# Regrouping plain fp32 matmuls in a fused vision block: joined groups in attention, one group per expert tile with the down product a tile later, and a first expert tile interleaved with the shared expert

## The chip, the cores and the metric

The kernel runs on one core of a Trainium2 chip. The time is device time in microseconds for one execution of the whole program; a comparison is made from several executions of each kernel on the same chip.

## The reference, cut to what matters

The program is one layer of a small vision transformer on 16 images of 36 tokens (576 tokens, width 256), all in fp32. Behind the patch embedding come differential attention with eight heads (so two softmaxes per head) and a feed-forward part, in which a shared expert of 704 hidden units works on every token and two of eight small experts (352 hidden units) on each.

```
x = layernorm(patches) ; x = layernorm(x @ W.T) + posemb
Q, K, V = proj(Wq), proj(Wk), proj(Wv)                  # 8 heads, 2 x 128
A1 = Q1 @ K1.T * scaling ; A2 = Q2 @ K2.T * scaling      # inside one image
O = (softmax(A1) - lam * softmax(A2)) @ V
O = O / rms(O) * rms_scale * (1 - LAMBDA_INIT)
h = layernorm(x + O @ Wo.T)
w = two largest of softmax(h @ Wg)
y = sum_e w_e * (silu(h @ W1_e) * (h @ W2_e)) @ W3_e
y = y + (silu(h @ Ws1) * (h @ Ws2)) @ Ws3
out = layernorm(h + y)
```

## The kernel before, in words

The order of the work on every engine is written out by hand, one function per engine, and engines meet at semaphores. A product of two fp32 operands is made in one of two ways. Most are **triples** (`mm3`, L417 to L420): both operands are split into a rounded high part and a remainder (type fp32r), and three products are summed. The others are **plain** fp32 matmuls: all transposes, the scores, `attend` (attention times tokens), the sums of squares, and the down product of an expert tile. In the trace a plain matmul that is not a transpose leaves two records, so six of them count as x12.

**Attention** runs over 16 units (head x half of the tokens), one per step `s`; steps 4 to 11 are a hardware loop, the others are unrolled. A step on TensorE makes the four projections of unit s+1 (`project`, 6 products each), transposes the attention of unit s-1 (`attn_transpose`), sums squares of a finished head (`square_sums`, odd steps), attends (`attend`), makes output tiles of a finished head (`output_tiles`: three in odd steps, two in even ones), scores of unit s+1 (`scores`) and values of unit s-1 (`values`). ScalarE copies the projections out of PSUM (`proj_copy`), makes the exponentials and rounds high parts; VectorE makes the row maximum (`row_max`), the sums, the remainders (`ax_lo` for the input of `values`, `o_lo` for its result) and the residual adds of output tiles (`add_tiles`); GpSimd weighs the exponentials (`weigh`).

**The feed-forward part.** TensorE makes shared chunks `up(v)` and `down(v)`, ten of twelve ahead of the experts (`EARLY`). Meanwhile GpSimd scatters the tokens' rows to slots sorted by expert. Then 16 expert tiles of 128 slots follow. A tile j needs on TensorE: `x_transposes(j)` of its rows, `expert_up(j, 0)` and `(j, 1)` (six triple products each), `hidden_transposes(j)`, `expert_down(j)`. ScalarE and VectorE make the columns' high and low parts (`columns_hi`, `columns`), silu and product (`expert_silu`, `expert_hidden`), copies of the transposed hidden units (`hidden_columns`), the split of the weights three tiles ahead, for tiles up to 15 (`weights_hi` on ScalarE, two halves of `weights_lo` on VectorE), and VectorE copies each result out of the one PSUM bank 6 (`result_rows`), from where GpSimd scatters it. The bank's hand-back is the wait in `expert_down`:

```
def expert_down(j, e):
    pe.wait_ge(e_hT, j + 1)
    ...
        pe.wait_ge(y_row, j)
    ...
        l = nc.tensor.matmul(ps[:, 6, 0:D], ehT[0:m, j % 2, c, :],
```

Between the early chunks and the first tile, `shared_rows(t)` transposes the shared result and `y_add(t)` adds it to the residual, whose banks the tiles then use.

Of the kernel before, what the change touches and what calls it, by code (L numbers as in the profile page):

```python
# [27 lines left out]
TILES = 5  # L28
# [37 lines left out]
def build(nc, x, tokw, consts, pe_tab, g2, wqk, wv, wo, ident_d, masks, wg, tri_d, route_d, s12, s3, w12, w3, wexp, out):  # L66
    ctx = ExitStack()
    with ctx:
# [355 lines left out]
        def _(pe):  # L424
# [185 lines left out]
            def step(s, it=0):  # L610
                if s + 1 < UNITS:
                    project(s + 1, it, 0)
                    project(s + 1, it, 1)
                if 1 <= s <= UNITS:
                    attn_transpose(s, it)
                if s + 1 < UNITS:
                    project(s + 1, it, 2)
# [4 lines left out]
                if 1 <= s <= UNITS:  # L622
                    attend(s - 1, it)
                if s >= 3:
                    if s % 2 == 1:
                        output_tiles((s - 3) // 2, it, (0, 1))
                    else:
                        output_tiles((s - 4) // 2, it, (3, 4))
                if s <= 2:
                    keep_busy(4, 6)  # L630
                if s >= 3 and s % 2 == 1:
                    output_tiles((s - 3) // 2, it, (2,))
                if s + 1 < UNITS:
                    scores(s + 1, it)
# [211 lines left out]
            down(EARLY - 2)  # L846
            down(EARLY - 1)
            for t in range(TILES):
                shared_rows(t)
            pe.wait_ge(owner_ready, 1)  # L850
            pe.wait_ge(ld_we, 16 * EXPERTS)
            e_next = expert_of(0)
            x_transposes(0)
            for j in range(SLOT_TILES):
                e = e_next
                expert_up(j, 0)
                if j == 0:
                    x_transposes(1)
                if j >= 1:
                    hidden_transposes(j - 1)  # L860
                expert_up(j, 1)
                if 1 <= j < SLOT_TILES - 1:
                    x_transposes(j + 1)
                if j + 1 < SLOT_TILES:
                    e_next = expert_of(j + 1)
                if j >= 1:
                    expert_down(j - 1, e_last)
                e_last = e
# [45 lines left out]
            hidden_transposes(SLOT_TILES - 1)  # L914
            up(EARLY, 0, (1,))
# [16 lines left out]
        def _(act):  # L932
# [71 lines left out]
            def step(s, it=0):  # L1004
                if s + 1 < UNITS:
                    proj_copy(s + 1, it, 0)
                    proj_copy(s + 1, it, 1)
                if 1 <= s <= UNITS:
                    attn_hi(s - 1, it)
                if s + 1 < UNITS:  # L1010
                    proj_copy(s + 1, it, 2)
                if s % 2 == 0 and s >= 1 and s + 1 < UNITS:
                    proj_copy(s + 1, it, 3)
                if 0 <= s < UNITS:
                    exponentials(s, it)
                if (s == 0 or s % 2 == 1) and s + 1 < UNITS:
                    proj_copy(s + 1, it, 3)
# [958 lines left out]
```

## Time and profile before

| | |
|---|---|
| median of three runs | 319.81 us (319.06 to 320.52) |
| profiled execution | 319.53 us, span 317.7 us |
| TensorE matmul, weight load busy | 302.4 us (95%), 289.1 us (91%) |
| VectorE, ScalarE, GpSimd busy | 221.7 us (70%), 167.0 us (53%), 152.7 us (48%) |

The span is the time from the program's first instruction to its last; the run's own time lies around it. PE is TensorE's matmul, PEld its weight load, DVE VectorE, ACT ScalarE, POOL GpSimd, SP the engine that issues most transfers. Matmuls overlap, so distances are read from start to start.

### The profile page before, as it was taken

The page shows a single profiled execution, that of the slowest core. Times are in us where ns is not written, and L with a number is a line of the kernel's source. Part 1 is how long each engine was busy: PE and PEld are TensorE (multiplying, and loading weights), DVE is VectorE, ACT ScalarE, POOL GpSimd, SP SyncE. Part 2 cuts the span into 40 slices and gives each one's busy share as a digit, 9 for nine tenths or more (in the row PEclk, how much of TensorE's full clock was granted, in tenths as well). Part 3 has the DMA queues.
Part 4 walks back from the last instruction along what each step waited for, and adds up shares of the span by engine and source line. Part 5 has one row for each costly group of instructions (what it writes and reads, how often), then busy time and mean ns, then how long its engine had stood idle before and what let it go on. Part 6 is the DMA issues. An engine that isn't in the chain of part 4 may idle for free.

```text
span 317.7 us, 6584 instructions
## 1 busy us (share of the span) xinstructions
PE 302.4 (95%) x2295; PEld 289.1 (91%) x2295; DVE 221.7 (70%) x530; ACT 167.0 (53%) x374; POOL 152.7 (48%) x167
## 2 busy tenths in 40 slices
PE   7998989999999999999999999999979999999993
PEld 7888979999999999999999999889968999999972
DVE  2987586766567665676687856688857888886225
ACT  3852647555665556554565533355526778663300
POOL 2372327756667566765664566417700442222214
PEclk9999999999999999999999999999999999999999
DMA  7921697070420704305046001003421222220052
GB/s 248 312 106 51 191 298 278 18 258 0 157 121 0 274 0 126 146 0 206 1 126 245 29 0 36 0 2 116 143 59 51 70 66 68 83 69 35 35 161 79
DMA packets 17816, 33.85 MB, mean 107 GB/s; under 512 B 2780, under 2 KB 11548, under 8 KB 16764
## 3 DMA queue, kind: packets, MB, share of 16 engines
q1 hardware_dynamic: 16572, 30.21, 29.1%
q0 software_dynamic: 1216, 3.28, 2.8%
q8 instruction: 16, 0.26, 0.3%
q14 instruction: 12, 0.10, 0.1%
HBM read 26.91 MB, written 6.57 MB: 105 GB/s over the span
## 4 chain that ended last, share of the span: by engine, by line
PE 78%; DVE 9%; DMA 4%; issue 3%; POOL 3%; ACT 1%; SPq 1%; POOLq 0%; DVEq 0%
PE ps L418 18%; PE ps L420 15%; PE ps L419 15%; PE ps L830 7%; PE ps L549 6%; PE ps L520 5%; PE ps L572 3%; PE ps L428 3%; DMA region<-in_x 2%; PE ps L819 2%; DMA ygot<-result_scratch 1%; PE ps L534 1%; PE ps L783 1%; DVE bns L1224 1%; DVE split_region L1234 1%
## 5 line engine op out<-in xcount | busy, mean ns | idle before, releaser
L1903 POOL DMA_INDIRECT result_scratch<-yrow,slot x16 | 18.5, 1155 | 54.6 <-DVE yrow L1717 54.6
L418 PE MATMUL ps<-hT,qks 128*128 128x288 f32 x128 | 39.8, 311 | 0.0
L934 ACT ACTIVATE oT<-ps,cst 128x288 fp32r<-128x288 f32 x32 | 16.0, 500 | 43.2 <-PE ps L420 43.2
L419 PE MATMUL ps<-hT,qks 128*128 128x288 f32 x128 | 37.7, 295 | 0.0
L420 PE MATMUL ps<-hT,qks 128*128 128x288 f32 x128 | 37.7, 294 | 0.0
L934 ACT ACTIVATE qkT<-ps 128x288 f32<-128x288 f32 x64 | 26.0, 410 | 20.9 <-PE ps L420 20.8
L1819 POOL TENSOR_TENSOR prob<-prob,rsum 108x648 f32<-108x648 f32 x15 | 19.1, 1270 | 35.5 <-DVE rsum L1331 35.5
L1343 DVE SCALAR_TENSOR_TENSOR hx<-ps,rinv,hx 128x256 f32<-128x256 f32 (+1 forms) x40 | 19.2, 480 | 15.4 <-PE ps L420 11.2
L1667 DVE TENSOR_TENSOR weu<-we,weu 128x704 fp32r<-128x704 f32 x32 | 27.4, 889 | 0.5
L418 PE MATMUL ps<-weu,xcol 128*128 128x352 f32 x64 | 24.9, 389 | 0.9 <-DVE xcol L1694 0.9
L1321 DVE TENSOR_REDUCE ssum<-prob 108x6 f32<-108x648 f32 x16 | 13.1, 820 | 16.4 <-ACT prob L988 16.4
L418 PE MATMUL ps<-os,oT 128*128 128x256 f32 (+1 forms) x80 | 24.5, 306 | 0.0
L418 PEld LDWEIGHTS ps<-hT,qks 128*128 128x128 f32 x128 | 24.1, 188 | 0.1
L419 PEld LDWEIGHTS ps<-hT,qks 128*128 128x128 f32 x128 | 24.1, 188 | 0.0
L420 PEld LDWEIGHTS ps<-hT,qks 128*128 128x128 f32 x128 | 24.0, 188 | 0.0
L830 PE MATMUL ps<-we,ehT 128*128 128x256 f32 (+3 forms) x96 | 23.6, 381 | 0.0
L428 PE MATMUL ps<-ones 128*128 128x128 f32 x158 | 21.9, 295 | 1.6 <-DVE mv L1205 1.6
L549 PE MATMUL ps<-aT,xg 108*128 108x108 f32 (+1 forms) x192 | 23.4, 272 | 0.0
L1777 POOL TENSOR_TENSOR qks<-qk_raw,qks 128x1024 fp32r<-128x1024 f32 (+1 forms) x8 | 21.4, 2680 | 3.9 <-ACT qks L934 3.9
L549 PEld LDWEIGHTS ps<-aT,xg 108*128 108x128 f32 (+1 forms) x192 | 23.0, 191 | 0.1
L420 PE MATMUL ps<-os,oT 128*128 128x256 f32 (+1 forms) x80 | 22.4, 280 | 0.0
L419 PE MATMUL ps<-os,oT 128*128 128x256 f32 (+1 forms) x80 | 22.4, 280 | 0.0
(203 smaller groups left out, 943.8 us busy)
## 6 DMA issues: line engine op xcount, KB each, us to landing
we<-in_wexp SPq DMA_DIRECT2D x8, 1088.0 KB, 5.4
qk_raw<-in_wqk SPq DMA_DIRECT2D x8, 512.0 KB, 6.7
slot_scratch<-zero SPq DMA_DIRECT2D x1, 2064.0 KB, 10.4
xrow<-slot_scratch SPq DMA_DIRECT2D x16, 129.0 KB, 2.1
v_raw<-in_wv SPq DMA_DIRECT2D x8, 256.0 KB, 2.9
o_raw<-in_wo SPq DMA_DIRECT2D x8, 256.0 KB, 3.0
region<-in_x SPq DMA_DIRECT2D x4, 384.0 KB, 5.8
r<-in_w SPq DMA_DIRECT2D x5, 256.0 KB, 2.8
```

What stands on the lines that cost most here:

```text
L418: nc.tensor.matmul(o, lhs[0], rhs[0], start=first, stop=False)
L419: nc.tensor.matmul(o, lhs[0], rhs[1], start=False, stop=False)
L420: return nc.tensor.matmul(o, lhs[1], rhs[0], start=False, stop=last)
L428: nc.tensor.matmul(ps[:, bank, 0:P], ones[:, :], ones[:, :], start=True, stop=True)
L549: l = nc.tensor.matmul(ps[:, k, GRP * g:GRP * g + n], xg[0:n, GRPS * (u % 2) + g, P * k:P * k + P], aT[0:n, GRP * g:GRP * g + n], start=Tr ...
L830: l = nc.tensor.matmul(ps[:, 6, 0:D], ehT[0:m, j % 2, c, :], we[0:m, part(e * EW + UPW + c * D, D)], start=c == 0, stop=c == HCH - 1)
L934: return nc.scalar.activation(o, i, ACT.Copy, scale=scale)
L1343: V.scalar_tensor_tensor(h[0:n, t, :], ps[0:n, bank, 0:D], rinv[0:n, t:t + 1], h[0:n, t, :], ALU.mult, ALU.add).then_inc(dve_f, 1)
L1667: V.tensor_tensor(weu[1][:, j % W_RING, n * half:n * half + n], we[:, part(e * EW + n * half, n)], weu[0][:, j % W_RING, n * half:n * half ...
L1777: return G.tensor_tensor(o, i, hi.bitcast(F32), ALU.subtract).then_inc(done, 1)
L1819: G.tensor_tensor(prob[:], prob[:], rsum[:, :].unsqueeze(2).broadcast_to([GRP, 2 * GRPS, GRP]), ALU.mult).then_inc(weighed, 1)
L1903: G.indirect_dma_start(ys_dram, bass.IndirectOffsetOnAxis(slot[:, j:j + 1], 0), yrow[:, j % 3, :], None, bounds_check=2 * TOK + SLOTS - 1) ...
```

## The change

Nothing is computed differently; the order of instructions changes on TensorE, ScalarE and VectorE. In an attention step, projections 0 to 2 come first, the transposes and sums of squares stand together, and so do `attend` and `scores`; output tiles follow. VectorE's residual adds move behind `ax_lo` and `row_max`. ScalarE copies projection 3 after the exponentials in every step. In the expert part, `x_transposes(0)` goes ahead of the last early `down`, and `expert_up(0, ...)` among the `shared_rows`; in a tile both up products come first, then the row transposes of tile j+1, the hidden transposes of tile j-1 and the down product of tile j-2 in one place. VectorE copies results (`result_rows(j - 2)`) behind the weight halves; the last half of tile 2's weights moves behind the `y_add`s.

```
 TensorE, an attention step
                 if s + 1 < UNITS:
-                    project(s + 1, it, 0)
-                    project(s + 1, it, 1)
+                    for j in range(3):
+                        project(s + 1, it, j)
                 if 1 <= s <= UNITS:
                     attn_transpose(s, it)
-                if s + 1 < UNITS:
-                    project(s + 1, it, 2)
                 if s % 2 == 1 and s >= 3:
                     square_sums((s - 3) // 2, it)
                 if s + 1 < UNITS:
                     project(s + 1, it, 3)
                 if 1 <= s <= UNITS:
                     attend(s - 1, it)
+                if s <= 2:
+                    keep_busy(4, 6)
+                if s + 1 < UNITS:
+                    scores(s + 1, it)
                 if s >= 3:
                     if s % 2 == 1:
-                        output_tiles((s - 3) // 2, it, (0, 1))
+                        output_tiles((s - 3) // 2, it, (0, 1, 2))
                     else:
                         output_tiles((s - 4) // 2, it, (3, 4))
-                if s <= 2:
-                    keep_busy(4, 6)
-                if s >= 3 and s % 2 == 1:
-                    output_tiles((s - 3) // 2, it, (2,))
-                if s + 1 < UNITS:
-                    scores(s + 1, it)
                 if 1 <= s <= UNITS:
                     values(s - 1, it)
 TensorE, the expert tiles
             down(EARLY - 2)
+            pe.wait_ge(ld_we, 16 * EXPERTS)
+            x_transposes(0)
             down(EARLY - 1)
-            for t in range(TILES):
+            expert_up(0, 0)
+            shared_rows(0)
+            shared_rows(1)
+            expert_up(0, 1)
+            x_transposes(1)
+            for t in range(2, TILES):
                 shared_rows(t)
-            x_transposes(0)
-            for j in range(SLOT_TILES):
+            e_past, e_last, e_next = 0, 0, expert_of(1)
+            for j in range(1, SLOT_TILES):
                 e = e_next
                 expert_up(j, 0)
-                if j == 0:
-                    x_transposes(1)
-                if j >= 1:
-                    hidden_transposes(j - 1)
                 expert_up(j, 1)
-                if 1 <= j < SLOT_TILES - 1:
+                if j + 1 < SLOT_TILES:
                     x_transposes(j + 1)
+                hidden_transposes(j - 1)
...
-                if j >= 1:
-                    expert_down(j - 1, e_last)
-                e_last = e
+                if j >= 2:
+                    expert_down(j - 2, e_past)
+                e_past, e_last = e_last, e
...
             up(EARLY, 0, (0,))
             hidden_transposes(SLOT_TILES - 1)
+            expert_down(SLOT_TILES - 2, e_past)
             up(EARLY, 0, (1,))
 ScalarE, an attention step
+                    for j in range(3):
+                        proj_copy(s + 1, it, j)
                 if 1 <= s <= UNITS:
                     attn_hi(s - 1, it)
-                if s + 1 < UNITS:
-                    proj_copy(s + 1, it, 2)
-                if s % 2 == 0 and s >= 1 and s + 1 < UNITS:
-                    proj_copy(s + 1, it, 3)
                 if 0 <= s < UNITS:
                     exponentials(s, it)
-                if (s == 0 or s % 2 == 1) and s + 1 < UNITS:
+                if s + 1 < UNITS:
                     proj_copy(s + 1, it, 3)
 ScalarE, the expert tiles
+                if v == EARLY - 1:
+                    columns_hi(0)
...
                 expert_silu(j)
+                if 1 <= j < SLOT_TILES - 1:
+                    columns_hi(j + 1)
                 if j >= 1:
                     hidden_columns(j - 1)
-                if 1 <= j < SLOT_TILES - 1:
-                    columns_hi(j + 1)
 VectorE, an attention step (two of the three places of add_tiles)
                     row_sum(s, it)
-                if adding:
-                    add_tiles(hd, it, tiles[0:1])
...
                     ax_lo(s - 1, it)
                 if adding and s % 2 == 1:
-                    add_tiles(hd, it, [2])
+                    add_tiles(hd, it, tiles)
...
                     row_max(s + 1, it)
+                if adding:
+                    add_tiles(hd, it, [2] if s % 2 == 1 else tiles)
 VectorE, the expert tiles
-                if v in (2, 4, 6, 8):
+                if v in (2, 4, 6):
...
+            columns(0)
             dve.wait_ge(pe_dn, EARLY - 1)
...
-            columns(0)
             columns(1)
+            expert_hidden(0)
             for t in range(2, TILES):
                 y_add(t)
+            weights_lo(2, 2, 1)
             for j in range(SLOT_TILES):
-                expert_hidden(j)
+                if j >= 1:
+                    expert_hidden(j)
                 if 1 <= j < SLOT_TILES - 1:
                     columns(j + 1)
-                if j >= 1:
-                    result_rows(j - 1)
                 if j + W_RING < SLOT_TILES:
                     for half in range(2):
                         weights_lo(j + W_RING, e_lo, half)
...
+                if j >= 2:
+                    result_rows(j - 2)
...
+            result_rows(SLOT_TILES - 2)
             hidden(EARLY)
             result_rows(SLOT_TILES - 1)
```

The built programs show where this puts the instructions. TensorE, an even step of attention: L549 is `attend`, L520 are the scores, the triples on `os` and `oT` are output tiles (rows with + stand there now, rows with - stood there).

```order
 L549 MATMUL ps<-aT,xg 128x72
+L513 REGISTER_ALU
+L515 REGISTER_ALU
+L520 MATMUL ps<-qkT 108x108 x2
+L520 MATMUL ps<-qkT 72x72
 L600 REGISTER_ALU
 L418 MATMUL ps<-os,oT 128x256
...
 L420 MATMUL ps<-os,oT 64x256
-L513 REGISTER_ALU
-L515 REGISTER_ALU
-L520 MATMUL ps<-qkT 108x108 x2
-L520 MATMUL ps<-qkT 72x72
```

The scores moved from behind the output tiles to right behind `attend`. VectorE, an even step (step 14), before: `ssum` and `rsum` are the softmax's sums, `hx` the residual adds, `axT` is `ax_lo`, `masked` and `smax` are `row_max`, `oT` is `o_lo`.

```order
L1321 TENSOR_REDUCE ssum<-prob 108x6
L1343 SCALAR_TENSOR_TENSOR hx<-ps,rinv,hx 128x256
L1325 RECIPROCAL rsum<-ssum 108x6
L1343 SCALAR_TENSOR_TENSOR hx<-ps,rinv,hx 64x256
L1331 TENSOR_SCALAR rsum<-rsum,nlam 108x3
L1364 TENSOR_TENSOR axT<-ps,axT 128x288 x2
L1306 TENSOR_TENSOR masked<-ps,mask 108x324 x2
```

The same place after the change:

```order
L1318 TENSOR_REDUCE ssum<-prob 108x6
L1322 RECIPROCAL rsum<-ssum 108x6
L1328 TENSOR_SCALAR rsum<-rsum,nlam 108x3
L1361 TENSOR_TENSOR axT<-ps,axT 128x288 x2
L1303 TENSOR_TENSOR masked<-ps,mask 108x324 x2
L1307 TENSOR_REDUCE smax<-masked 108x6
L1340 SCALAR_TENSOR_TENSOR hx<-ps,rinv,hx 128x256
L1340 SCALAR_TENSOR_TENSOR hx<-ps,rinv,hx 64x256
```

Both adds went from ahead of the splits to behind the row maximum. VectorE, an expert tile early in the loop, before: `ehid` is `expert_hidden`, `xcol` and `slot` are `columns`, `yrow` is `result_rows`, `weu` are the weight halves.

```order
L1711 TENSOR_TENSOR ehid<-ps,esil 128x352
L1694 TENSOR_TENSOR xcol<-ps,xcol 128x256
L1697 SCALAR_TENSOR_TENSOR slot<-xrow,spare 128x1
L1717 COPY yrow<-ps 128x256
L1667 TENSOR_TENSOR weu<-we,weu 128x704 x2
```

After:

```order
L1705 TENSOR_TENSOR ehid<-ps,esil 128x352
L1687 TENSOR_TENSOR xcol<-ps,xcol 128x256
L1690 SCALAR_TENSOR_TENSOR slot<-xrow,spare 128x1
L1660 TENSOR_TENSOR weu<-we,weu 128x704 x2
L1711 COPY yrow<-ps 128x256
```

The copy of the result went behind both weight halves, and it is that of one tile earlier.

## Rows read from the trace of the kernel before

**Rows 1.** The page of the profile: busy time of each engine, share of the span, instructions.

```profile
PE 302.4 (95%) x2295; PEld 289.1 (91%) x2295; DVE 221.7 (70%) x530; ACT 167.0 (53%) x374; POOL 152.7 (48%) x167
```

**Rows 2.** TensorE in order of time, steps 7, 8 (start us, duration, engine, line, operation).

```profile
106.97 1.20 PE L520 MATMUL ps<-qkT 128*108 128x108 f32 x12
...
108.20 0.29 PE L419 MATMUL ps<-axT,vs 128*128 128x288 f32 x1
...
115.90 1.21 PE L520 MATMUL ps<-qkT 128*108 128x108 f32 x12
...
117.36 0.29 PE L419 MATMUL ps<-axT,vs 128*128 128x288 f32 x1
```

**Rows 3.** VectorE in order of time, step 8.

```profile
116.10 0.48 DVE L1343 SCALAR_TENSOR_TENSOR hx<-ps,rinv,hx 64x256 f32<-64x256 f32 x1
...
116.63 0.81 DVE L1364 TENSOR_TENSOR axT<-ps,axT 128x288 fp32r<-128x288 f32 x2
```

**Rows 4.** TensorE in order of time, step 7: first two products behind attend.

```profile
104.62 0.36 PE L418 MATMUL ps<-os,oT 128*128 128x256 f32 x1
...
104.83 0.28 PE L419 MATMUL ps<-os,oT 128*128 128x256 f32 x1
```

**Rows 5.** TensorE, VectorE in order of time, step 1; in brackets idle before, and releaser.

```profile
43.18 0.46 PE L534 MATMUL ps<-ident,attn 108*108 108x108 f32 x3 [1.41 <-DVE attn L1339]
...
47.70 0.81 DVE L1364 TENSOR_TENSOR axT<-ps,axT 128x288 fp32r<-128x288 f32 x2
```

**Rows 6.** ScalarE and TensorE in order of time, step 13.

```profile
164.61 0.74 ACT L988 ACTIVATE prob<-prob 108x648 f32<-108x648 f32 x1 [2.24 <-DVE prob L1316]
...
165.26 0.39 ACT L934 ACTIVATE qkT<-ps 128x288 f32<-128x288 f32 x1
...
165.00 0.36 PE L418 MATMUL ps<-os,oT 128*128 128x256 f32 x1
```

**Rows 7.** Waits of the whole run: waiter, releaser, us in total, times, longest.

```profile
PEld ps L534 <- POOL attn L1823: 0.3, 1, 0.3
```

**Rows 8.** TensorE in order of time, entry of the expert part.

```profile
233.98 0.40 PE L418 MATMUL ps<-hh,w3s 128*128 128x288 f32 x1 [1.01 <-DVE hh L1644]
...
237.63 0.43 PE L418 MATMUL ps<-weu,xcol 128*128 128x352 f32 x1 [0.93 <-DVE xcol L1694]
...
241.56 0.55 PE L819 MATMUL ps<-ident,ehid 128*128 128x128 f32 x3 [0.32 <-DVE ehid L1711]
```

**Rows 9.** Transfers of tile xrow (first one alone); VectorE in order of time (y_add).

```profile
L398 SPq DMA_DIRECT2D xrow<-slot_scratch x1: 327/327/327, 231.2 to 231.2; - x1
...
DMA to landing us min/median/max: 2.2/2.2/2.2
...
240.01 1.07 DVE L1722 TENSOR_TENSOR hx<-ps,hx 128x256 f32<-128x256 f32 x3
```

**Rows 10.** TensorE, ScalarE, VectorE in order of time, expert tiles 2 and 3.

```profile
246.68 0.38 PE L783 MATMUL ps<-ident,xrow 128*128 128x128 f32 x2
...
246.90 1.46 PE L830 MATMUL ps<-we,ehT 128*128 128x256 f32 x6
...
250.45 0.38 PE L783 MATMUL ps<-ident,xrow 128*128 128x128 f32 x2
...
247.10 0.38 ACT L934 ACTIVATE xcol<-ps 128x256 fp32r<-128x256 f32 x1 [0.60 <-PE ps L783]
...
247.38 1.37 ACT L934 ACTIVATE weu<-we 128x1408 fp32r<-128x1408 f32 x1
...
249.72 0.54 ACT L934 ACTIVATE ehT<-ps 128x256 f32<-128x256 f32 x2
...
248.40 0.42 DVE L1717 COPY yrow<-ps 128x256 f32<-128x256 f32 x1 [0.33 <-PE ps L830]
...
248.78 1.70 DVE L1667 TENSOR_TENSOR weu<-we,weu 128x704 fp32r<-128x704 f32 x2
```

**Rows 11.** TensorE in order of time, the last expert down product.

```profile
299.07 1.56 PE L830 MATMUL ps<-we,ehT 128*128 x6
```

More of the change, by code:

```diff
@@ L846, in _ @@
             down(EARLY - 2)
+            pe.wait_ge(ld_we, 16 * EXPERTS)
+            x_transposes(0)
             down(EARLY - 1)
-            for t in range(TILES):
-                shared_rows(t)
-            pe.wait_ge(owner_ready, 1)
-            pe.wait_ge(ld_we, 16 * EXPERTS)
-            e_next = expert_of(0)
-            x_transposes(0)
-            for j in range(SLOT_TILES):
+            expert_up(0, 0)
[4 more added lines that the diff above has]
+            for t in range(2, TILES):
+                shared_rows(t)
+            e_past, e_last, e_next = 0, 0, expert_of(1)
+            for j in range(1, SLOT_TILES):
                 e = e_next
                 expert_up(j, 0)
-                if j == 0:
-                    x_transposes(1)
-                if j >= 1:
-                    hidden_transposes(j - 1)
                 expert_up(j, 1)
-                if 1 <= j < SLOT_TILES - 1:
+                if j + 1 < SLOT_TILES:
                     x_transposes(j + 1)
+                hidden_transposes(j - 1)
                 if j + 1 < SLOT_TILES:
+                    if j + 1 == EXPERTS:
+                        pe.wait_ge(owner_ready, 1)
                     e_next = expert_of(j + 1)
-                if j >= 1:
-                    expert_down(j - 1, e_last)
-                e_last = e
+                if j >= 2:
+                    expert_down(j - 2, e_past)
+                e_past, e_last = e_last, e
             hidden_rows = [a[:, :, :].rearrange("p a n -> p (a n)") for a in hh]
@@ L1005, in step @@
                 if s + 1 < UNITS:
-                    proj_copy(s + 1, it, 0)
-                    proj_copy(s + 1, it, 1)
+                    for j in range(3):
+                        proj_copy(s + 1, it, j)
                 if 1 <= s <= UNITS:
                     attn_hi(s - 1, it)
-                if s + 1 < UNITS:
-                    proj_copy(s + 1, it, 2)
-                if s % 2 == 0 and s >= 1 and s + 1 < UNITS:
-                    proj_copy(s + 1, it, 3)
                 if 0 <= s < UNITS:
                     exponentials(s, it)
-                if (s == 0 or s % 2 == 1) and s + 1 < UNITS:
+                if s + 1 < UNITS:
                     proj_copy(s + 1, it, 3)
@@ L1142, in _ @@
             copy(yT[:, 0, HALF:TOK], ps[:, 6, 0:HALF]).then_inc(y_second, 1)
-            columns_hi(0)
             columns_hi(1)
@@ L1388, in step @@
                     row_sum(s, it)
-                if adding:
-                    add_tiles(hd, it, tiles[0:1])
-                if 0 <= s < UNITS:
                     row_reciprocal(s, it)
-                if adding:
-                    add_tiles(hd, it, tiles[1:2])
-                if 0 <= s < UNITS:
                     lambda_scale(s, it)
```

## Prediction

> **What bounds the kernel now.** I read the engine lines first: TensorE's matmuls are busy 95% of the span, weight loads 91%, VectorE 70%, ScalarE 53% [rows 1]. A busy matmul engine is not one at its peak, so I went on to the order of time on TensorE and looked only for what repeats and for waits. In attention the even steps lose a quarter of a microsecond each: from the start of the scores to the second product of `values` 1.23 us pass in an odd step (step 7, from 106.97 to 108.20) and 1.46 in an even one (step 8, from 115.90 to 117.36) [rows 2]. VectorE shows why: in an even step the second residual add starts at 116.10, and the splits of `axT` for which `values` waits come behind it, at 116.63 [rows 3]. Elsewhere in attention TensorE waits visibly at two places only, for the first transposed attention (1.41 us) and for the last but one (0.3) [rows 5, 7]. In the expert part there are three idle stretches at the entry, 1.01, 0.93 and 0.32 us [rows 8], and then none: a tile takes 3.77 us, from 246.68 to 250.45 [rows 10], the sum of its matmuls. So the end is set by the length of TensorE's own work, by the waits at a few places, and, in the new order, by whatever VectorE or ScalarE delivers later than TensorE comes for it.
>
> **The change, part by part.** No arithmetic is added or removed; a term is a wait that goes or comes. Gains carry a minus.
>
> *Attention, even steps (-1.4).* The adds move behind `ax_lo` and `row_max`. `ax_lo` then follows `lambda_scale` directly; TensorE comes to `values` after scores and two output tiles, some 2.5 us after `attend` ends as before, and the splits are ready more than 1 us ahead. 1.46 - 1.23 = 0.23, six even steps (4, 6, ..., 14): 1.4. What is late next: nothing in these steps, since `row_max` of the next unit starts right after the earlier scores, and the adds run beside `values`.
>
> *Plain groups joined (-0.5).* Scores stand behind `attend` now, without products between. After a plain group the first triple's second product comes 0.21 later where 0.12 is usual [rows 4], so a join can save 0 to 0.09. The later neighbours (scores to output tiles) still pay it once. I take the middle, 0.04 for the twelve steps 3 to 14. In the expert tile I take nothing: there the matmuls alone already give the 3.77 of [rows 10] (row transposes 0.22, from 246.68 to 246.90; hidden transposes, half as many again, 0.33; the down product 1.30, its 1.46 less the overlap with its successor; twelve products of 0.16), so a switch has no room in it.
>
> *Step 1 (-0.15).* Projection 2 is done before the wait of 1.41 [rows 5], which would give back up to 0.8. But the next wait takes it: `values` of unit 0 hangs on VectorE's two splits for it, which run from 47.70 to 48.51 [rows 5], at the end of VectorE's own chain, that the change leaves alone. Bounds 0 and 0.8; near the lower one.
>
> *Step 15's transposes (-0.2).* They waited 0.3 for GpSimd's attention [rows 7], which hangs on `lambda_scale`; that now precedes the adds. 0.2 of it was idle.
>
> *Step 13 (+0.7).* Scores need projection copy 3, which ScalarE does behind the exponentials, in odd steps before and after. In step 13 the exponentials come late (164.61, since VectorE first splits shared weights), the copy ends at 165.65 [rows 6]. Before, output tiles began at 165.00 [rows 6] and covered this; now scores are next and TensorE waits 0.7. In the other steps the exponentials are not held up by weight splits, and by the same durations (0.74 and 0.39 [rows 6]) the copy ends some 0.4 before scores are due; that margin is thin, and its loss is in the upper bound.
>
> Attention: -1.4 - 0.5 - 0.15 - 0.2 + 0.7 = **-1.55**; bounds -2.4 and -0.8.
>
> *Entry of the expert part (+0.3).* The second weight half of tile 2 (0.85 us, half of a pair's 1.70 [rows 10]) leaves VectorE's queue ahead of `hidden(9)`, so `down(9)` could start at 233.2 instead of 233.98. But `x_transposes(0)` now stands before it, and its rows are requested at 231.2 and need 2.2 [rows 9]: both start at 233.4 to 233.7. From row transposes to usable columns it takes 0.42 to ScalarE's start, 0.38 for its copy [rows 10], as much again as in the yrow copy (0.42 [rows 10]) for VectorE's split and 0.1 of hand-overs, 1.3 in all. Tile 0's columns are thus ready about when `down(9)` and a short wait (0.3) are over; tile 1's are covered, but for 0.45, by the eight transposes of 0.11 that TensorE still has there; `expert_up(1, 1)` waits 0.5 for the last of the `y_add`s, of which three take 1.07 [rows 9]; and `expert_up(2, 0)` waits 1.6, because `columns(2)` now stands behind those adds, three weight halves (2.5) and two `expert_hidden`. Added up with the work in between, the row transposes of tile 3, at 246.68 before, start at 245.35. At that point the hidden transposes and the down product of one tile (0.33 + 1.30) are still owed, so the net is 1.63 - 1.33 = +0.3. Bounds -0.7 (the last wait does not come) and +1.0.
>
> *The tile loop (+2.9).* Results leave PSUM bank 6 by `result_rows`, and `expert_down` of the next tile waits for that. Before, the copy stood ahead of the weight halves: `yrow` at 248.40, halves at 248.78 [rows 10], and the bank was free two microseconds early. Now it stands behind them. Count from the start x of a tile's row transposes. ScalarE copies the columns from x+0.42 to 0.80, then the hidden columns, whose transposes follow the row transposes at x+0.22 and end near 0.70; these take 0.54, and the weights 1.37 more [rows 10], overlapping by 0.1: done at 2.55. VectorE's two halves, 1.70, end at 4.30; the copy of 0.42 (it starts a little before they end) at 4.65; TensorE sees it at 4.70. TensorE wants the bank at 3.77 + 0.22 + 0.33 = 4.32. So `expert_down` waits 0.38, and 0.1 more passes until its first weights are in: 0.48. The next tile is then late by 0.48, while its own copy counts from a start that was not late (4.70 against 4.80): no wait. So every second one of the products 1 to 11, while weights are still split (tiles up to 12): six times 0.48, 2.9. Bounds: 0, if the copy came in time, and eleven times, 5.3.
>
> What a waiting product holds up: its row shows transposes that waited until 241.56 [rows 8]; the six products behind them had their last input at 241.08 (240.01 + 1.07 [rows 9]) and still came after. The Trainium skill ("TensorE: Matmul & The Clock Gate", Part 3, "The mechanism") says so as a rule: matmuls start and end strictly in program order, only weight loads are pulled ahead. By row and rule the twelve products behind a waiting down product can't fill its 0.38; if they could, this term would be 0 and the time 318.1.
>
> *Tail (-0.2).* Before, the last down product started late and took 1.56 instead of 1.46 [rows 10, 11]; now another down product lies ahead of it and covers its hidden columns. The order from `expert_up` of the last tile to the stores is otherwise the same work.
>
> **Sum.** -1.55 + 0.3 + 2.9 - 0.2 = +1.45 on the profiled execution's 319.53 (span 317.7): 321.0. The median of the three runs is 319.81, 0.3 above it and inside their spread, so I leave the sum at 321.0. What a measurement can tell from no change is about 0.5%, 1.6 us: up to 318.2 is faster, from 321.4 on slower.
>
> **Rivals.**
> *The bank is free in time.* If ScalarE's weights or VectorE's halves end 0.4 sooner than I count, the loop costs nothing: 319.53 - 1.45 = 318.1. For it: VectorE is busy only seven tenths. Against: every link of the chain has its own row and hands over at once. It decides at 4.32 us after the row transposes.
> *The wait closes on itself.* If the late copy also delays the next tile's `expert_hidden` and columns on VectorE, each of the eleven products waits 0.48: 319.53 + 1.45 + 2.4 = 323.4. Against: by my count VectorE is free again 0.9 us into the next tile, and columns then have 0.1 to spare; that little is what speaks for it.
> *A switch between plain and triple products costs its face value.* If the 0.09 of [rows 4] were a price per group, joining would save it in about 18 places of attention (one in an even, two in an odd step) and 14 tiles: 2.9 instead of 0.5, so 321.0 - 2.4 = 318.6. Against: the tile's 3.77 has no room for it.
> *Attention's gain does not come*, since another split or copy is late instead: 321.0 + 1.55 = 322.5. It decides at the second `ax_lo` ending before output tiles do.
>
> **How the numbers follow.** Forecast 0.45, its own range 320.2 to 321.8 (a third of it above 321.4); bank free in time 0.20, some half of it under 318.2; switches 0.13, a third under 318.2; every tile waits 0.12; attention's gain lost 0.10. Faster: 0.10 + 0.04 = 0.14. Slower: 0.15 + 0.12 + 0.10 = 0.37. Same: 0.49. The range 318.0 to 322.8 leaves out the best of the second and third case and most of the fourth, under 2 in 10.
>
> **What would show it.** Right: in even steps `values` follows its predecessor without a gap; scores of step 13 start after a wait of 0.7 for ScalarE; `expert_up` of tile 2 starts after an idle 1.6; in tiles 2 to 13 every second `expert_down` is preceded by an idle of 0.4 that ends with VectorE's `yrow`, and two tiles take 8.0 us instead of 7.5. Wrong: tiles of 3.77 throughout, or of 4.2 throughout; an even step still 9.2 us long; idle time at a place not named here.

## The result and the profile after

The changed kernel takes 322.78 us (median of four, 322.41 to 324.24) where the kernel before takes 319.76: a ratio of 1.0075, with an interval of 1.0041 to 1.0109. It is slower: the medians lie 3.0 us apart, and the ratio, which is not the quotient of these two medians, gives 2.4 us on 319.8, with 1.3 to 3.5 for the interval. The forecast was 321.0 in a range of 318.0 to 322.8. The profiled execution took 322.90 us with a span of 321.1, against 319.53 and 317.7.

On the page of the profile TensorE stays the bound, with about the same share as in [rows 1]:

```profile
PE 304.5 (95%) x2295; PEld 290.1 (90%) x2295; DVE 221.3 (69%) x530; ACT 167.5 (52%) x374; POOL 149.8 (47%) x167
```

The span says little about the parts. I took five landmarks on TensorE and compared distances between them, from start to start (for the last product its end):

| stretch on TensorE | before, us | after, us | difference | forecast |
|---|---|---|---|---|
| program start to the last `values` | 194.48 | 193.10 | -1.38 | -1.55 |
| last `values` to the router's ranks | 16.38 | 17.34 | +0.96 | 0 |
| ranks to the row transposes of tile 3 (and 1.63 us of work still owed) | 35.82 | 34.24 + 1.63 | +0.05 | +0.3 |
| row transposes of tile 3 to those of tile 15 | 45.24 | 49.07 | +3.83 | +2.9 |
| from there to TensorE's last product (the owed work done) | 21.04 | 22.55 - 1.63 | -0.12 | -0.2 |
| TensorE's last product to the end of the span | 4.75 | 4.75 | 0 | 0 |

The sum is +3.34, the difference of the spans. Two of the rows are less firm than their hundredths. The way to the last `values` holds the start of the program, which differs from execution to execution: in the profiles of six kernels with this attention it took 193.10 to 196.14. From the first `values` to the last it is 146.13 before and 144.79 after, -1.34, and 144.75 to 144.84 in the first three experiments with this attention. The way from the row transposes of tile 15 to TensorE's last product took 20.6 to 21.0 us in four profiles with the expert part of before, so its -0.12 can't be told from nothing.

*Attention.* TensorE in order of time, step 8 after the change, the last of the output tiles and the first two products of `values`:

```profile
116.31 0.28 PE L420 MATMUL ps<-os,oT 128*64 128x256 f32 x1
...
116.42 0.29 PE L418 MATMUL ps<-axT,vs 128*128 128x288 f32 x1
...
116.56 0.30 PE L419 MATMUL ps<-axT,vs 128*128 128x288 f32 x1
```

There is no bracket and no gap: the second product comes 0.14 us after the first, where [rows 2] had it a quarter of a microsecond late. In the hardware loop, steps of even number became 0.2 us shorter (9.15 to 8.95), odd ones 0.05 (10.95 to 10.90). ScalarE and TensorE in step 13:

```profile
163.15 0.74 ACT L988 ACTIVATE prob<-prob 108x648 f32<-108x648 f32 x1 [2.23 <-DVE prob L1313]
...
163.80 0.39 ACT L934 ACTIVATE qkT<-ps 128x288 f32<-128x288 f32 x1
...
164.24 0.98 PE L520 MATMUL ps<-qkT 128*108 128x108 f32 x8 [0.49 <-ACT qkT L934]
```

ScalarE's copy of projection 3 (`qkT`) ends at 164.19, and the scores, that were covered by output tiles in [rows 6], wait for it. The bracket counts idle time from the modelled end of the product before; from start to start the excess is 0.65.

*The router's stretch.* TensorE in windows of 2 us (columns: busy time and instructions of TensorE, its weight loads, VectorE, ScalarE, GpSimd; the granted TensorE clock; DMA share and GB/s):

```profile
204.00:206.00 2.00, 2.00 (x19) 1.91 (x17) 0.74 (x3) 1.79 (x3) 0.00 (x0) 1.00 0.00 0
...
206.00:208.00 2.00, 2.00 (x15) 1.90 (x15) 1.63 (x14) 0.99 (x2) 0.02 (x1) 0.65 0.03 8
...
208.00:210.00 2.00, 2.00 (x10) 1.86 (x9) 1.63 (x14) 0.43 (x2) 1.17 (x1) 0.50 0.00 0
...
210.00:212.00 2.00, 2.00 (x30) 1.80 (x29) 1.06 (x7) 2.00 (x3) 0.00 (x0) 1.00 0.00 0
```

The granted clock is 1.00 up to 206, falls in the next window (0.65), is 0.50 from 208 to 210 (the lower of the two levels, 1.2 GHz) and 1.00 again behind it. Thirteen products of 288 columns come every 0.24 us there instead of every 0.13. That is 1.4 us, of which 0.96 show in the table: before the change TensorE stood idle for 0.44 us in this stretch, just ahead of the ranks. Nothing of the change touches this code.

*Entry of the expert part.* TensorE: row transposes of tile 0, the second up product of tile 1, the first of tile 2, row transposes of tile 3.

```profile
232.81 0.41 PE L779 MATMUL ps<-ident,xrow 128*128 128x128 f32 x2 [0.48 <-issue]
...
239.49 0.43 PE L418 MATMUL ps<-weu,xcol 128*128 128x352 f32 x1 [0.32 <-DVE hx L1716]
...
242.66 0.43 PE L418 MATMUL ps<-weu,xcol 128*128 128x352 f32 x1 [1.39 <-DVE xcol L1687]
...
244.68 0.38 PE L779 MATMUL ps<-ident,xrow 128*128 128x128 f32 x2
```

The wait of tile 2 for `columns(2)` is there (1.39 us, forecast 1.6), and so is that of tile 1 for the last `y_add` (0.5 from start to start).

*The tile loop.* TensorE: row transposes (`xrow`) of tiles 4, 5 and 6, and between them down products (`we`).

```profile
248.43 0.38 PE L779 MATMUL ps<-ident,xrow 128*128 128x128 f32 x2
...
249.44 1.53 PE L826 MATMUL ps<-we,ehT 128*128 128x256 f32 x6 [0.30 <-DVE yrow L1711]
...
252.73 0.38 PE L779 MATMUL ps<-ident,xrow 128*128 128x128 f32 x2
...
253.27 1.46 PE L826 MATMUL ps<-we,ehT 128*128 128x256 f32 x6
...
256.50 0.38 PE L779 MATMUL ps<-ident,xrow 128*128 128x128 f32 x2
```

VectorE around the first of these down products: both weight halves, the copy of the result, and the columns (`xcol`) of the next tile.

```profile
247.27 1.70 DVE L1660 TENSOR_TENSOR weu<-we,weu 128x704 fp32r<-128x704 f32 x2 [1.21 <-ACT weu L934]
...
248.88 0.42 DVE L1711 COPY yrow<-ps 128x256 f32<-128x256 f32 x1
...
249.64 0.41 DVE L1687 TENSOR_TENSOR xcol<-ps,xcol 128x256 fp32r<-128x256 f32 x1
```

This is the pattern that was forecast. The halves end near 248.97, the copy at 249.30, and the down product that needs PSUM bank 6 starts at 249.44, 0.47 us later than it would without the wait (the row transposes to that start: 1.01 us, against 0.54 in the next tile). The tile takes 4.30 us, the next one 3.77, two of them 8.07 (forecast 8.0). The twelve up products behind it did not fill the gap, but they could not have: VectorE made their columns only from 249.64 to 250.05. So the rule of the Trainium skill on program order ("TensorE: Matmul & The Clock Gate", Part 3, "The mechanism") is not tested by these rows; [rows 8] agree with it, where products whose last input was there at 241.08 came behind transposes that waited until 241.56.

Later it grows. The same rows from the row transposes of tile 11 to those of tile 13:

```profile
277.12 0.38 PE L779 MATMUL ps<-ident,xrow 128*128 128x128 f32 x2
...
277.85 1.56 PE L826 MATMUL ps<-we,ehT 128*128 x6
...
281.17 0.38 PE L779 MATMUL ps<-ident,xrow 128*128 128x128 f32 x2
...
282.12 1.56 PE L826 MATMUL ps<-we,ehT 128*128 x6 [0.24 <-DVE yrow L1711]
...
285.45 0.38 PE L779 MATMUL ps<-ident,xrow 128*128 128x128 f32 x2
```

Now the other tile is late as well: 4.05 us from 277.12 to 281.17, 4.28 from there to 285.45. From tile 3 to tile 15 six tiles are longer than the 3.77 of before by 0.50 to 0.52, and four more by 0.13, 0.13, 0.28 and 0.26: 3.06 and 0.79. So ten of these twelve tiles are late, and two are not.

### The profile page after: what moved, and what is told of

The parts are those of the page before. It is cut to its first block, busy times and chain, and to the rows that moved or that the text cites. A ratio compares the mean times of both kernels' runs of the same rounds, so it can differ in the third digit from the quotient of the medians.

```text
span 321.1 us, 6583 instructions
## 1 busy us (share of the span) xinstructions
PE 304.5 (95%) x2295; PEld 290.1 (90%) x2295; DVE 221.3 (69%) x530; ACT 167.5 (52%) x374; POOL 149.8 (47%) x167
## 4 chain that ended last, share of the span: by engine, by line
PE 76%; DVE 12%; DMA 4%; issue 3%; ACT 2%; POOL 1%; SPq 1%; POOLq 0%; DVEq 0%
PE ps L418 18%; PE ps L420 16%; PE ps L419 16%; PE ps L826 7%; PE ps L549 6%; PE ps L520 5%; PE ps L572 2%; PE ps L428 2%; DMA region<-in_x 2%; DMA ygot<-result_scratch 1%; PE ps L815 1%; PE ps L534 1%; DVE bns L1221 1%; DMA result_scratch<-yrow,slot 1%; DVE split_region L1231 1%
## 5 line engine op out<-in xcount | busy, mean ns | idle before, releaser
L1900 POOL DMA_INDIRECT result_scratch<-yrow,slot x16 | 15.8, 985 | 61.4 <-DVE yrow L1711 61.4
L1824 POOL TENSOR_TENSOR sqs<-sq 128x288 f32<-128x288 f32 x16 | 13.0, 810 | 40.8 <-ACT sq L1002 40.6
L826 PE MATMUL ps<-we,ehT 128*128 128x256 f32 (+3 forms) x96 | 24.3, 389 | 1.6 <-DVE yrow L1711 1.6
L418 PE MATMUL ps<-weu,xcol 128*128 128x352 f32 x64 | 23.6, 369 | 2.1 <-DVE xcol L1687 1.7
L418 PE MATMUL ps<-os,oT 128*128 128x256 f32 (+1 forms) x80 | 24.4, 305 | 0.0
L549 PE MATMUL ps<-aT,xg 108*128 108x108 f32 (+1 forms) x192 | 23.6, 273 | 0.0
L1368 DVE SCALAR_TENSOR_TENSOR oT<-ps,cst,oT 128x288 fp32r<-128x288 f32 x32 | 16.6, 517 | 10.2 <-ACT sq L1002 10.1
L549 PEld LDWEIGHTS ps<-aT,xg 108*128 108x128 f32 (+1 forms) x192 | 22.9, 191 | 0.1
L419 PE MATMUL ps<-os,oT 128*128 128x256 f32 (+1 forms) x80 | 22.4, 280 | 0.0
```

The source lines that it names most:

```text
L418: nc.tensor.matmul(o, lhs[0], rhs[0], start=first, stop=False)
L419: nc.tensor.matmul(o, lhs[0], rhs[1], start=False, stop=False)
L549: l = nc.tensor.matmul(ps[:, k, GRP * g:GRP * g + n], xg[0:n, GRPS * (u % 2) + g, P * k:P * k + P], aT[0:n, GRP * g:GRP * g + n], start=Tr ...
L826: l = nc.tensor.matmul(ps[:, 6, 0:D], ehT[0:m, j % 2, c, :], we[0:m, part(e * EW + UPW + c * D, D)], start=c == 0, stop=c == HCH - 1)
L1368: V.scalar_tensor_tensor(oT[1][:, (u // 2) % 2, e, cols], ps[:, 2 + e, 0:HALF], rms[:, e:e + 1], oT[0][:, (u // 2) % 2, e, cols].bitcast(F32),
```

## Experiments

Ratios are to the kernel before, run on the same chip beside each group: its median was 320.37 us beside experiments 1 to 4, 321.07 beside 7 to 10 and 320.82 beside 5, 6, 11 and the repeat. A time is to be set beside its own one of these, not beside a time of another group.

**1. The copy of the result ahead of the weight halves (`e1_copy_first`).**

```
                     columns(j + 1)
+                if j >= 2:
+                    result_rows(j - 2)
                 if j + W_RING < SLOT_TILES:
                     for half in range(2):
                         weights_lo(j + W_RING, e_lo, half)
...
-                if j >= 2:
-                    result_rows(j - 2)
```

> The changed kernel, with VectorE's copy of a result (result_rows) moved ahead of the two weight halves of the same tile; nothing else. My theory: the 3.8 us that the tile loop lost are TensorE's waits for PSUM bank 6, which this copy hands back late. Then no down product is preceded by a wait, tiles come every 3.75 to 3.77 us, and the time falls by 3.8 us, to 319.0. Rival: the new order itself (row transposes, hidden transposes and down product in one place) makes columns or hidden units late; then tiles of 4.2 us stay and the time is within 1 us of 322.8.

318.75 us, ratio 0.9948 (0.9923 to 0.9972). Against the changed kernel's 1.0075 that is 1.27% or 4.1 us. TensorE, row transposes of tiles 3, 4 and 15 and one down product:

```profile
244.19 0.38 PE L779 MATMUL ps<-ident,xrow 128*128 128x128 f32 x2
...
247.97 0.38 PE L779 MATMUL ps<-ident,xrow 128*128 128x128 f32 x2
...
248.51 1.46 PE L826 MATMUL ps<-we,ehT 128*128 128x256 f32 x6
...
289.48 0.38 PE L779 MATMUL ps<-ident,xrow 128*128 128x128 f32 x2
```

Tile 3 to tile 15 takes 45.29 us, 3.78 less. No down product in the loop waits. The place of one copy on VectorE turns the slower kernel into one faster than the kernel before.

**2. Two PSUM banks for the results (`e2_two_banks`).** This leaves the copy late and takes away only what it holds up.

```
-                else:
-                    pe.wait_ge(y_row, j)
+                elif j >= 2:
+                    pe.wait_ge(y_row, j - 1)
...
-                    l = nc.tensor.matmul(ps[:, 6, 0:D], ehT[0:m, j % 2, c, :],
+                    l = nc.tensor.matmul(ps[:, 6 + j % 2, 0:D], ehT[0:m, j % 2, c, :],
...
-                V.tensor_copy(yrow[:, j % 3, :], ps[:, 6, 0:D]).then_inc(y_row, 1)
+                V.tensor_copy(yrow[:, j % 3, :], ps[:, 6 + j % 2, 0:D]).then_inc(y_row, 1)
```

Behind the loop, the residual that uses bank 7 waits for all results now.

> The changed kernel, with the results of odd tiles in PSUM bank 7 and those of even tiles in bank 6; the copy stays behind the weight halves. If the bank's hand-back is the cause, the late copy costs nothing now: tiles of 3.75 to 3.77 us, 319.0 us. Rival: the late copy costs because VectorE comes later to the hidden units and columns behind it; then the time stays above 322.

319.54 us, ratio 0.9961 (0.9935 to 0.9987). TensorE, row transposes of tiles 7, 8 and 9:

```profile
259.39 0.38 PE L779 MATMUL ps<-ident,xrow 128*128 128x128 f32 x2
...
263.20 0.38 PE L779 MATMUL ps<-ident,xrow 128*128 128x128 f32 x2
...
267.29 0.38 PE L779 MATMUL ps<-ident,xrow 128*128 128x128 f32 x2
```

Tile 3 to 15 takes 45.65 us: 3.4 of the 3.8 come back without moving the copy, so the bank is the cause. The rival has most of the rest: one tile of 4.09, the one after VectorE's extra split of shared weights, in which VectorE's columns come late.

**3 and 4. Attention alone, and VectorE's part of it alone (`e3_attention`, `e4_adds_late`).** The third is the kernel before with all of the attention edits of the diff, the fourth has of these only VectorE's (`add_tiles` behind `ax_lo` and `row_max`).

> The kernel before with the attention part of the change alone. My theory: the last values product comes 1.4 us sooner and all of it reaches the end: 318.4 us. Rival: with attention in this order the clock falls in the router's stretch behind it, as in the profile after (0.79 there), which takes back 0.95: 319.4 us and a granted clock under 0.9 between 203 and 212 us.

> The kernel before with VectorE's residual adds moved behind ax_lo and row_max, and TensorE's and ScalarE's order as before. My theory: the wait of the even steps is VectorE's order alone, so these steps take 8.9 to 9.0 us as in the changed kernel, the wait for GpSimd before the last transposes goes too, and there is no wait in step 13, whose scores stay behind the output tiles: 1.4 + 0.2 less, 318.2 us. Rival: the gain needs scores next to attend on TensorE; then even steps stay at 9.15 us and the time at 319.8; or the output tiles wait for the later adds, and it is slower.

Attention alone: 319.56 us, ratio 0.9953 (0.9932 to 0.9973), 1.5 us less by the ratio and 0.8 by the medians. Its profiled execution had the lower clock from 208 to 215 us, so theory and rival both have something for them. VectorE's part alone: 321.87 us, ratio 1.0034 (1.0012 to 1.0056), a miss. Its even steps are 8.93 us, as forecast. But two waits came, on TensorE in steps 13 and 15:

```profile
167.13 0.39 PE L418 MATMUL ps<-os,oT 128*128 128x256 f32 x1 [1.40 <-DVE hx L1343]
...
180.87 0.43 PE L534 MATMUL ps<-ident,attn 108*108 108x108 f32 x3 [1.16 <-DVE hx L1343]
```

In step 13 the third output tile waits 1.40 for the add of the first, which now stands behind the softmax's sums, for which VectorE waits for late exponentials, and behind the splits; in step 15 the transposes wait 1.16 for the last add, into whose PSUM bank they write. The two steps take 2.5 us more together. Of the two kernels with later adds, only the one whose output tiles come after the scores has them free of cost.

**5. The other half: TensorE's and ScalarE's order alone (`e11_scores_early`).**

> The kernel before with attention's new order on TensorE and ScalarE, and VectorE's order as before. My theory: the two moves of attention need each other. Output tiles now stand right before values, and VectorE adds them up ahead of the splits that values needs, so values waits 0.3 to 0.4 us in odd steps and 1.0 in even ones: 8 us in all, 326 to 327 us. Rival: it is TensorE's order that gains; then 318.5.

329.41 us in one execution, slower than I wrote. TensorE, first product of `values` in an odd and in an even step:

```profile
90.05 0.41 PE L418 MATMUL ps<-axT,vs 128*128 128x288 f32 x1 [0.20 <-DVE axT L1356]
...
100.29 0.40 PE L418 MATMUL ps<-axT,vs 128*128 128x288 f32 x1 [1.06 <-DVE axT L1356]
```

0.2 and 1.06 us of waiting by the brackets, for VectorE's splits behind the adds; even steps take 10.25 us, odd ones 11.4 (9.15 and 10.95 before). Neither half gains alone; the 1.4 us belong to both.

**6. The expert part alone (`e5_expert`).** The kernel before with the diff's expert edits.

> The kernel before with the expert part of the change alone. My theory: the two parts add up. The change took 0.75% more than the kernel before and attention alone 0.47% less, so this one takes 1.2% more, a ratio of 1.012: 3.8 us from the tile loop (row transposes of tile 15 come 49.0 us after those of tile 3 instead of 45.2) and some 0.3 from the entry. Rival: the loop's waits or the entry depend on what attention left behind; then the ratio is below 1.009 or above 1.015.

324.44 us, ratio 1.0128 (1.0091 to 1.0164); tile 3 to 15 takes 49.12 us. The parts add up: 1.0128 times 0.9953 is 1.0080, where the whole change had 1.0075.

**7. Why the later tiles wait longer (`e9_static`).** As the changed program stands, TensorE, the down product of a tile whose expert is read from memory (tile 8 on; `ISA` works out an address):

```
L815 MATMUL ps<-ident,ehid 96x128
L786 TENSOR_LOAD owner
L786 ISA x2
L826 ISA [waits y_row,e_hT]
L826 MATMUL ps<-we,ehT 128x256
```

The wait sits on the address step, so this step and the weight load come behind it. VectorE's weight halves have such a step behind their waits as well: from the split for tile 8 on they start 0.15 us after ScalarE's part ends, where 0.03 was usual. The experiment fixes the expert:

```
-                    expert_down(j - 2, e_past)
+                    expert_down(j - 2, (j - 2) % EXPERTS)
...
-                        weights_lo(j + W_RING, e_lo, half)
+                        weights_lo(j + W_RING, (j + W_RING) % EXPERTS, half)
```

> The changed kernel with the expert of tiles 8 to 15 fixed to tile number minus 8 in the down product and in VectorE's weight remainders, in place of the expert read from memory, so these tiles compute with other weights. My theory: from tile 8 on the waits grew (two tiles take 8.06 us at first and 8.33 later) because the address of the expert is worked out behind the wait, 0.16 on TensorE and 0.12 on VectorE; with fixed addresses two tiles take 8.05 us throughout, and row transposes of tile 15 come 48.3 us after those of tile 3 instead of 49.1. Rival: the waits grow because VectorE falls behind from tile to tile; then 49.1 stays.

TensorE, row transposes of tiles 11 to 13, to be set beside those of the changed kernel above:

```profile
277.64 0.38 PE L779 MATMUL ps<-ident,xrow 128*128 128x128 f32 x2
...
278.19 1.46 PE L826 MATMUL ps<-we,ehT 128*128 128x256 f32 x6
...
281.41 0.38 PE L779 MATMUL ps<-ident,xrow 128*128 128x128 f32 x2
...
282.41 1.53 PE L826 MATMUL ps<-we,ehT 128*128 128x256 f32 x6 [0.28 <-DVE yrow L1711]
...
285.71 0.38 PE L779 MATMUL ps<-ident,xrow 128*128 128x128 f32 x2
```

3.77 and 4.30 us again, to the end: tile 3 to 15 takes 48.37 us, 0.70 less than in the changed kernel, and 3.13 more than before, six times 0.52. This edit fixes both addresses at once; the trace of the changed kernel tells them apart. Of its four late tiles between the long ones, the first two (0.13) come while only VectorE's splits have the address step, and the other two (0.28 and 0.26) when TensorE's product has it too. In the changed kernel the down product of tile 8 on starts 0.27 us after the copy's end, and here, as for the earlier tiles, 0.15; so the address costs TensorE 0.12, not the 0.16 that I had put. The time is from one execution, 322.60 us.

**8 to 10. The two other waits (`e6_copy3`, `e7_weights_later`, `e8_all`, and the last once more as `e12_all_again`).** All stand on the first experiment.

```
 ScalarE, an attention step
+                if s == 13:
+                    proj_copy(s + 1, it, 3)
                 if 0 <= s < UNITS:
                     exponentials(s, it)
-                if s + 1 < UNITS:
+                if s != 13 and s + 1 < UNITS:
                     proj_copy(s + 1, it, 3)
 VectorE, the expert tiles
-                if j + W_RING < SLOT_TILES:
+                if 1 <= j and j + W_RING - 1 < SLOT_TILES:
                     for half in range(2):
-                        weights_lo(j + W_RING, e_lo, half)
+                        weights_lo(j + W_RING - 1, e_lo, half)
...
```

> The changed kernel with the result copy ahead of the weight halves (the kernel of the first experiment, 318.75 us) and, in step 13 alone, projection copy 3 ahead of the exponentials on ScalarE. My theory: TensorE's wait of 0.65 before the scores of step 13 goes and the rest stays: 318.1 us, last values product at 192.6 instead of 193.2. Rival: the exponentials, now 0.4 later, make the next transposes late; then step 14 waits, and the time stays at 318.75.

> The kernel of the first experiment (318.75 us) with the weight halves of tiles 3 to 15 one tile later on VectorE, so that columns(2) no longer stands behind two halves more at the entry. My theory: expert_up of tile 2 waits 0.5 instead of 1.37 us and the gain of 0.85 stays: 317.9 us. Rival: the halves now come too late for their own tile; then expert_up waits in each tile from 3 on and the time is above 319.

> Result copy first, weight halves one tile later, and projection copy 3 first in step 13, together on the changed kernel. If the three waits are independent the gains add up: 318.75 - 0.65 - 0.85 = 317.25 us, a ratio of 0.990 to the kernel before. Rival: one of the gains is used up by another wait, 318 or more.

> The kernel with all three repairs once more, beside the filled one on the same chip: 0.993 of the kernel before, some half of the executions with a mean clock under 0.993, and the fastest near 317.8.

Medians 319.09, 318.99, 318.98 and 318.13 us; ratios 0.9940 (0.9918 to 0.9961), 0.9925 (0.9899 to 0.9950), 0.9930 (0.9905 to 0.9954), and 0.9928 (0.9907 to 0.9948) again. The ratio of 0.990 that the three gains would give together was missed. The single steps lie inside each other's intervals, and in that of the first experiment, so the times don't show any of these gains; the traces must. With copy 3 first the scores of step 13 don't wait; it gains 0.54 (11.19 us for the step instead of 11.73), the rest goes into 0.15 of waiting at the third output tile. With the halves later, TensorE at the entry of tile 2 (here in `e8_all`):

```profile
241.26 0.38 PE L779 MATMUL ps<-ident,xrow 128*128 128x128 f32 x2
...
242.57 0.43 PE L418 MATMUL ps<-weu,xcol 128*128 128x352 f32 x1 [0.60 <-DVE xcol L1689]
...
244.59 0.38 PE L779 MATMUL ps<-ident,xrow 128*128 128x128 f32 x2
```

The wait is 0.60 instead of 1.39, and tile 2 takes 3.33 us instead of 4.14. Both mechanisms are shown in the traces; together they are worth 1.35 us on TensorE, of which the ratios show some 0.6 (0.9948 to 0.9928); their intervals tell this neither from nothing nor from 1.35. The version with all three repairs beats both kernels: 0.72% faster than the kernel before, 1.5% than the changed one.

**11. The low clock (`e10_filled`).** Ahead of the router's products TensorE stands idle for VectorE, in the changed kernel:

```profile
202.69 0.44 PE L671 MATMUL ps<-ident,hx 128*128 128x128 f32 x2 [0.69 <-DVE hx L1456]
```

Among the products behind it are 20 router products of at most 16 columns. In the first experiment the same rows of the clock are

```profile
206.00:208.00 2.00, 2.00 (x20) 2.00 (x20) 1.63 (x12) 1.11 (x2) 0.00 (x0) 1.00 0.04 8
...
208.00:210.00 2.00, 1.56 (x23) 1.28 (x21) 1.74 (x16) 0.45 (x2) 1.18 (x1) 1.00 0.00 0
```

> The kernel with all three repairs and four plain products more that only keep TensorE busy, in its idle stretch of 0.69 us ahead of the router's last transposes. Theory: the low clock of the router's stretch (206 to 214 us), which took back some 0.95 us in some executions, follows on this idle stretch; then the clock stays at 1.00 there, no execution has a mean clock under 0.993, and the median is that of the undisturbed executions, 317.8. Rival: the low clock has another reason (the narrow router products of 16 columns, or none inside the program); then executions with 0.984 to 0.992 come as often as without the filling, about half of them, and the median stays at 319.

317.93 us, ratio 0.9917 (0.9887 to 0.9946). The gap is closed, and the granted clock is 1.00 through the stretch in this execution, as it is in the profile of the unfilled kernel's repeat:

```profile
201.88 1.06 PE L428 MATMUL ps<-ones 128*128 128x128 f32 x8
...
202.78 0.40 PE L671 MATMUL ps<-ident,hx 128*128 128x128 f32 x2
```

But two of its six executions had a mean clock of 0.985 and 0.990, and of the unfilled kernel's twelve, three lay under 0.993 (I had expected half). The theory wrote "none": it falls, or at least this idle stretch is not the only reason. The mean clock is a blunt sign, too: it does not tell where the clock fell, and the five profiled executions with the fall in this stretch had means of 0.988 to 0.994, the ones without any fall before the tail 0.996 to 0.998. The same low means appear in executions of the kernel before (0.987 to 0.999 in those 33 beside the first experiment). The filled kernel's interval overlaps that of the unfilled. What starts the fall stays open.

## Why the prediction held, and where its sum was off

**The forecast case came true in its mechanism**: down products wait for the bank, at the rows and with the releaser that were named, every second one by half a microsecond. The sign holds. That the range holds is luck: its end, 322.8, lies 0.02 us above the median, and two of the four executions are beyond it. By the thresholds of the prediction the result is "slower", to which it had given 0.37, and not "same", which had 0.49. The sum was 1.9 us short of the profiled execution, in two terms; the differences of the other terms cancel.

**The tile loop (forecast +2.9, measured +3.83) was mis-sized.** In the tile from 244.68 its chain is right to a few hundredths: weight parts done at 2.56 after the row transposes (forecast 2.55; the terms as written give 2.61, since the overlap of 0.1 comes twice), copy ended at 4.62 (4.65), product started at 4.76 (4.80). The step that failed is "its own copy counts from a start that was not late (4.70 against 4.80): no wait". Its margin was 0.1 us, and it forgot that for tiles 8 to 15 an address is worked out behind the wait, on VectorE (0.12) and on TensorE (0.12). So four of the other tiles waited as well, for 0.8 us in all. With fixed addresses the loop costs 3.13. The 0.2 left is in the size of the six waits, 0.52 instead of 0.48: each costs some 0.06 more than its length, since the product behind it takes 1.53 us instead of 1.46.

**The router's stretch (forecast nothing, measured +0.96) lay outside the argument.** The profile of before showed a clock of 1.00 there, and one profile can't tell what other executions get. The first experiment, with the same attention, has 16.39 us for this stretch, as before. So this part of the difference is of the profiled execution; without it the spans would differ by 2.4, which is also what the ratio gives. That agreement is no proof: the three other executions of the changed kernel had mean clocks of 0.997 to 1.000 and took 322.41, 322.66 and 324.24 us, not a microsecond less than the profiled one. How much of the medians' difference is the clock's is open.

**Attention (-1.55, measured -1.38).** Even steps 1.5 together, odd ones 0.2, step 15's transposes 0.3: 2.0 against the 2.1 of the three terms. Step 13 +0.68 (forecast +0.7). Step 1 gave 0.03 (forecast 0.15), which the differing start hides: its transposes wait 0.63 instead of 1.41, and what is won ends at VectorE's splits, as the lower bound said. The prediction gave the gain of the even steps to VectorE's move, and alone it does give it (8.93 us); what the prediction had not seen is that the move by itself costs 2.5 us in steps 13 and 15, so that the gain needs TensorE's order too.

**Entry and tail.** The entry fits (+0.05, and +0.39 in the first experiment, against +0.3). The tail's -0.12 against -0.2 lies inside what this stretch differs between executions.

**The rivals.** *Bank free in time* and *attention's gain lost* are refuted by the traces. *Every tile waits* is right in part: ten of the eleven products waited. But four of them so briefly that their tiles grew by 0.13 to 0.28 and not by 0.48, and experiment 7 shows the address as their reason, not late columns. *A switch at face value* is refuted for the tile: without waits the loop takes 45.23 us (`e12_all_again`), before 45.24. In attention an odd step became 0.05 shorter, where the two places of this rival would have given 0.18 and the forecast took 0.04.

## What to carry to other kernels

Where one buffer is handed back by an engine with a long queue, its hand-back belongs ahead of the work that has time; follow the chain over two periods, since a late hand-back delays the next start and then meets a later user. A margin of 0.1 us in such a chain is none: count the address arithmetic that stands behind a wait. And a gain from reordering two engines may belong to the pair: here VectorE's order alone cost 1 us, and TensorE's and ScalarE's 9.

## What was not expected of the hardware

The down product and the weight halves whose address comes from a register take their wait on the address step: 0.12 us more per wait on TensorE and on VectorE, invisible where nothing waits (the first experiment has the same address steps and tiles of 3.77 us). TensorE's granted clock fell to its lower level (0.50) for 3.4 to 6.8 us in the router's stretch in five of the profiled executions (the changed kernel's among them) and not in the others of nearly the same program; in that of the kernel with later weights it fell between 14 and 18 us instead (0.68 and 0.50), behind a stretch from 12 to 14 in which TensorE was busy for 0.21 us. Filling the idle 0.69 us ahead of the router did not rule it out.
